# Four of the eight V copies of chunks 0 to 2 moved from SyncE's DMA queue to ScalarE's

**Profile.** How to read it: one execution, slowest core, us unless ns; L and a number is a source line. 1 busy time by engine, 2 the same in 40 slices (tenths; PEclk the granted TensorE clock), 3 DMA queues, 4 the chain that set the end, 5 groups by cost and what they waited for, 6 DMA issues and landing times.

```text
span 423.8 us, 10248 instructions; the slowest of 8 cores (415.3 to 423.8 us)
## 1 busy us (share of the span) xinstructions
PE 370.9 (88%) x4223; PEld 296.3 (70%) x4223; DVE 260.1 (61%) x591; ACT 224.1 (53%) x344; POOL 148.6 (35%) x102
## 2 busy tenths in 40 slices
PE   0878999987999997999999999899999988586675
PEld 0734678875778686777778787677778777475674
DVE  5846899866167485968158586976324334675423
ACT  3532878667927406465927415576838265755000
POOL 1012439116854306325754307235927044000000
PEclk9989999998999999899999999999999999999989
DMA  7999000114597862783796953973784893999975
GB/s 217 296 334 325 11 0 2 56 36 134 126 250 204 271 188 73 248 257 108 227 270 193 302 159 123 274 240 131 202 183 146 201 211 95 226 272 231 317 272 225
DMA packets 35024, 80.87 MB, mean 191 GB/s; under 512 B 4929, under 2 KB 21314, under 8 KB 31394
## 3 DMA queue, kind: packets, MB, share of 16 engines
q1 hardware_dynamic: 34402, 79.63, 65.0%
q10 hardware_dynamic: 576, 0.59, 0.6%
HBM read 21.94 MB, written 18.87 MB: 96 GB/s over the span
## 4 chain that ended last, share of the span: by engine, by line
PE 22%; ACT 13%; DMA 10%; DVE 10%; SPq 7%; issue 7%; POOL 5%; ACTq 0%; DVEq 0%
PE pcd L1386 10%; ACT big L527 6%; DMA vv<-hl 5%; SPq L348 4%; DMA big<-big 4%; ACT hl L540 3%; SPq L321 3%; POOL hl L470 3%; DVE big L1056 3%; PE pab L1268 3%; DVE mx L865 3%; POOL xs L487 2%; PE pab L1269 2%; PE pab L1270 2%; DVE big L1068 2%
## 5 line engine op out<-in xcount | busy, mean ns | idle before, releaser
L1386 PE MATMUL pcd<-vv,k_h 64*64 64x288 f16 x1664 | 83.6, 292 | 9.4 <-DVE big L1068 7.1
L487 POOL TENSOR_TENSOR xs<-big,xs 128x480 fp32r<-128x480 f32 (+1 forms) x60 | 70.2, 1199 | 57.6 <-ACT xs L558 57.6
L470 POOL TENSOR_TENSOR hl<-big,hl 128x1152 f16<-128x1152 f32 x24 | 55.4, 2315 | 93.5 <-ACT hl L540 92.5
L1068 DVE SCALAR_TENSOR_TENSOR big<-pcd,kout,big 128x576 f32<-128x576 f32 x64 | 51.6, 812 | 39.5 <-PE pcd L1386 39.4
L1268 PE MATMUL pab<-fh,dynh 128*128 128x480 f32 (+1 forms) x180 | 72.0, 400 | 2.0 <-DVE fl L1039 1.7
L1270 PE MATMUL pab<-fh,dynl 128*128 128x480 f32 (+1 forms) x180 | 69.2, 385 | 0.0
L1269 PE MATMUL pab<-fl,dynh 128*128 128x480 f32 (+1 forms) x180 | 69.1, 384 | 0.0
L1386 PE MATMUL pcd<-vv,k_l 64*64 64x288 f16 x832 | 65.3, 291 | 2.6 <-issue 2.5
L527 ACT ACTIVATE big<-big,b_t,s_t 128x1152 f32<-128x1152 f32 x32 | 42.8, 1337 | 41.5 <-DMA big<-big 34.7
L1386 PEld LDWEIGHTS pcd<-vv,k_h 64*64 64x64 f16 x1664 | 49.4, 107 | 20.2 <-issue 10.0
L1056 DVE SCALAR_TENSOR_TENSOR big<-pcd,cols,big 128x480 f32<-128x480 f32 (+1 forms) x80 | 51.3, 695 | 10.0 <-PE pcd L1270 10.0
(11 more groups left out here) (158 smaller groups left out, 562.0 us busy)
## 6 DMA issues: line engine op xcount, KB each, us to landing
big<-big SPq DMA_DIRECT2D x124, 144.0 KB, 3.3
out<-big SPq DMA_DIRECT2D x15, 1152.0 KB, 5.6
vv<-hl SPq DMA_DIRECT2D x96, 156.5 KB, 4.3
big<-x SPq DMA_DIRECT2D x12, 1152.0 KB, 9.7
big<-x SPq DMA_DIRECT2D x8, 576.0 KB, 10.1
xs_half<-hl SPq DMA_DIRECT2D x16, 156.5 KB, 5.7
big<-kw SPq DMA_DIRECT2D x1, 2048.0 KB, 30.6
fh_half<-fl_half SPq DMA_DIRECT2D x8, 156.5 KB, 6.5
```

The costliest lines, as they stand in the source:

```text
L470: pool.tensor_tensor(hl_data(n, c, g, 1), x_planes(n, c, g).rearrange("p (q a w) -> p q a w", q=2, w=HW), hl_data(n, c, g, 0), ALU.subtrac ...
L487: pool.tensor_tensor(xs_natural(1, n, i), by_plane(x_tile(n, c, t)), f32(xs_natural(0, n, i)), ALU.subtract).then_inc(xs_lo, 1)
L1068: vec.scalar_tensor_tensor(out=dst, in0=acc, scalar=kout[:, 2:3], in1=dst, op0=ALU.mult, op1=ALU.add).then_inc(out_done, 1)
L1386: ins = pe.matmul(acc, w_[64 * h:64 * h + 64, p, tap, :], v[64 * h:64 * h + 64, j, low, rows, kc:kc + HW], start=tap == 0 and term == 0, s ...
```

**Old kernel.**

| | us |
|---|---|
| time, median of 3 runs | 423.68 (422.89 to 427.30) |
| the profiled execution's own time | 425.56 |
| its span, slowest core | 423.8 |
| spans of the eight cores | 415.3 to 423.8 |
| PE matmul busy | 370.9 (88%) |
| DVE busy | 260.1 (61%) |
| ACT busy | 224.1 (53%) |
| POOL busy | 148.6 (35%) |
| DMA queue of SP, share of 16 engines | 65.0% |

**Task.**

```python
def _L0_conv_ref(x, Wc, bc, Wkk, bkk, Wck, bck, b_ad, Wf, bf):
    f = relu(einsum('oc,nchw->nohw', Wc, x) + bc)            # "a": 512 -> 128 channels
    gs = stack([g_kern, sk])                                 # from means and 16x16 maxima of x
    dynW = relu(einsum('oj,ncjkl->nockl', Wck, gs) + bck)    # a 3x3 kernel per image
    y = vmap(conv_one)(f, dynW) + b_ad                       # "b": 3x3, 128 -> 128
    return einsum('oc,nchw->nohw', Wf, y) + bf               # "c": 128 -> 512

def _L1_conv_ref(x, kernels, batch_size):                    # "d": 32 groups of 16 channels, 3x3
    return conv_general_dilated(x, kernels, window_strides=(1, 1), padding='SAME',
                                feature_group_count=batch_size)

x = x + _L0_conv_ref(_gn(x), ...)     # x: (32, 512, 48, 48) float32; _gn: group norm, 32 groups
x = x + _L1_conv_ref(_gn(x), kernels, 32)
```

**Change tried.** In steps 1 to 3, the four DMAs of the upper planes (g = 1) of chunks 0, 1 and 2 are no longer issued by SP: `copy_v` returns at once for them. ACT issues the same four DMAs, on its own queue, at three fixed places of its order, after waiting for the low part of both halves (`hl_lo`) and for the `d_pair`s that read the V buffer before. Chunk 3 and all copies of the last image stay on SP.

```diff
             def copy_v(n, c, g):
+                if g == 1 and n < N - 1 and c < Q - 1:
+                    return
                 sp.wait_ge(hl_lo, 2 * (n * Q + c) + g + 1)
...
+            def copy_v_upper(n, c):
+                act.wait_ge(hl_lo, 2 * (n * Q + c) + 2)
+                reached(act, d_mm, n * PAIRS + (c - 2 + 1) * PER_CHUNK)
+                if n == 0 and c == 0:
+                    act.wait_ge(act_moments, 4)
+                if n == 0 and c == 1:
+                    act.wait_ge(f_lo, NT)
+                for h in range(2):
+                    for cr in (2, 3):
+                        lo = GUARD + cr * 2 * WINDOW - PITCH * (cr % 2) - cr // 2
+                        act.dma_start(v_at(n, c)[64 * h + cr:64 * h + 64:4, :, :, :].rearrange("p j s m -> p j (s m)"),
+                                      hl_at(n, c)[h::2, lo:lo + 2 * WINDOW]).then_inc(v_in[c][1], 16)
...
                 y_high(n, 0)
+                copy_v_upper(n - 1, 0)
                 x_high(n, (14, 15))
                 high_half(n - 1, 1, 0)
                 high_half(n - 1, 1, 1)
                 x_high(n, (16, 17))
+                copy_v_upper(n - 1, 1)
                 f_high(n, 3)
...
                 for c in range(Q):
                     square(n, c, 0)
+                copy_v_upper(n - 1, 2)
                 f_high(n, 4)
```

**Estimate beforehand.** The prediction took PE to bound the kernel where the change acts. Three stalls of about 1 us, plus 0.5 for `f_high`, less 1 for T copies, gave about +2.5 us: 426.0 us, range 421.5 to 431.0.

**Effect.** Slower: a run takes 3.9% more time than it did.

The changed kernel takes 441.13 us (median of 4 runs, 440.06 to 442.16) against 425.49 us for the kernel before beside it. The ratio is 1.0386, with a 95% interval of 1.0333 to 1.0439: 3.9% slower, or about 16 us. In some executions of either kernel the cores of one die show a lower granted clock and take some per cent longer; the ratios leave these out (one of 432.43 us before), and the last experiment compares cores 4 to 7 alone, which kept 0.97 or more in its runs.

A forecast was written before the change was run, and what follows sets the result against it.

The forecast's parts named there:

- PE bounds the middle of the steps, and freeing SP cannot help there.: Middle of step 2: PE is busy 52.76 of 53.00 us, so freeing SP cannot shorten the step.
- ACT's issues end about 2 us later than SP's did, and the load of x slips ahead of the copies.: Chunk 0, step 2: last issue near 212.6 instead of 210.6 us; SP's next load some 2 us earlier, ahead of the copies.
- The copies then land so that PE stalls 0.5 to 2 us, three stalls of about 1 us.: First matmuls reading V, due at 215.87 us in step 2: copies land at 216 to 218, three stalls of about 1 us.
- A stall costs its own length.: In the sum, the three PE stalls of about 1 us each were counted with nothing added behind them.
- Behind chunk 1, `f_high` (the high part of the first layer's result) is late by under 1 us, and that is all.: Behind chunk 1: `f_high` comes under 1 us later, entered in the sum as 0.5 us.
- SP's earlier T copies give back about 1 us.: T copies on SP's queue go out earlier, worth perhaps 1 us in all, subtracted in the sum.

The follow-up runs named there:

- the last experiment: Loads of chunks 0, 1 and 2 of images 2 and 3 cut to 128 of 2304 columns in both kernels: 416.1 us with the change, 411.8 without.

**Why the prediction was wrong.**

The measured 441.13 us lie well outside the predicted range of 421.5 to 431.0.

The main cause of the slower time is the order of transfers that the change gives up. With one queue, SP issued the V copies first and the loads of the next image behind them; with four of the eight on ACT's queue, SP runs on and its loads go out ahead of them. PE then stalls at the first matmuls that read the V copies of chunk 0 (the first pair): in the two steps that load x these stalls, with the lower clock behind them, put 6.6 and 6.8 us on PE's mean lag, which ends at 15.9. With the loads of chunks 0 to 2 of images 2 and 3 cut to 128 of 2304 columns, the change costs 4.3 us instead of 15.6 (cores 4 to 7). And with the load put ahead of the upper four copies of chunk 0 on SP alone, no V copy on ACT, the kernel before becomes 1.46% slower, about 6 us. The reverse, the copies on ACT's queue with SP's load held back until they are issued, was not run.

Point by point:

- *PE bounds the middle of the steps, and freeing SP cannot help there.* Right: no step became shorter.
- *ACT's issues end about 2 us later than SP's did, and the load of x slips ahead of the copies.* Right. In step 2 the last issue ends 6.8 us after SP's first copy of the chunk, where it had been 4.9, and the load goes out at 214.97, ACT's first copy at 215.84.
- *The copies then land so that PE stalls 0.5 to 2 us, three stalls of about 1 us.* This step failed. The copies landed 8.3 us after their last issue in step 2, where before it had been 2.8, and PE waited 4.8 us there and 5.7 in step 1. The prediction took 5.1 us for the landing, from four copies on ACT's queue in a stretch without a load of x, and never priced the load itself, 1,152 KB: its records ran from 216.2 to 222.0 us, and none of ACT's copies had a record before 220.4. With 8.3 for 5.1 its own sum (last issue near 212.6) has the copies land at 220.9, 5.0 us after the first pair was due at 215.87. Where no big load is in the way the step holds: step 3, which loads no x, has 1.3 us, and with the loads of chunks 0 to 2 cut the three stalls are 0.3, 1.8 and 1.3 (core 4).
- *A stall costs its own length.* The sum takes this for granted, and for the long stalls it is not so: behind the 5.7 us stall in step 1 TensorE was granted 0.50 of its clock (1.2 GHz of 2.4) from 124 to 128 us, where the same matmuls had 1.00. The mean lag grew from 3.9 to 5.9 us over the first two pairs of step 1 and from 11.2 to 13.2 in step 2, and did not grow behind the 1.3 us stall of step 3.
- *Behind chunk 1, `f_high` (the high part of the first layer's result) is late by under 1 us, and that is all.* In the changed kernel PE lost almost nothing here (0.2 us for the low parts of x), but it was late already. With chunk 0 back on SP's queue and only chunks 1 and 2 on ACT's, the kernel still took 434.27 us, ratio 1.0168, and PE waited 4.6 us for the low parts of x behind chunk 1 in step 1. There the last of chunk 1's copies, issued just behind a load, took 11.5 us to land. So it is luck that this step's 0.5 us did no harm in the sum: it does not measure what moving chunk 1 costs.
- *SP's earlier T copies give back about 1 us.* Not seen; the wait that hangs on the last of them grew. The T copies of chunk 3 (the residual in output layout) go out when a store has landed, in step 2 of the kernel before 9.3 us after its issue; in the changed kernel it is 11.3, with ACT's copies of chunk 2 in part ahead of the store instead of behind it. PE's waits for the chain behind them, ahead of a `c_tile`, went from 4.3 to 8.1 us on the slowest core. That chunk 2's place is the reason is read from the traces and was not tried by itself.

ACT's own 22 us of issuing (36 issues of about 0.6 us) by itself accounts for no more than the 4.3 us left over, as it is in the kernel with the loads cut as well. What part of these is ACT's later issue and what part the T copies beside it stays open, and so does what the later issue adds where the loads are in the way.

The Trainium skill, in "DMA: Bandwidth & Descriptors", section "Issuing engines are not separate DMA queues", says that transfers started by different engines run on the same 16 DMA engines, and that issuing from several saves only the time of issuing. The trace agrees: 2.4 us of issuing per place left SP, the two queues shared the engines with 58.3 and 42.3% from 220 to 226 us, and the copies of chunk 0 took 8.3 us to land instead of 2.8.

**What to carry to other kernels.**

In this kernel one queue's order acted as a priority. Before a part of its transfers is moved to another engine, look at what the freed queue will issue next, and price the moved transfers as standing behind the largest load in it. Issue a transfer that PE waits for ahead of a load that nothing needs soon: behind it the copies took 8 us to land on either queue. Read the landing time in the stretch concerned, not the median over the run (5.0 us here, against 8.4 in that stretch), and reckon a stall of several microseconds on PE with the lower clock behind it (about 2 us more behind the stalls of 5.7 and 4.8 us here, nothing behind one of 1.3).

**What the runs showed of the hardware.**

A second queue did not let the small copies pass a load that had been issued 0.9 us ahead of them. Between 216 and 220 us of step 2 the 16 DMA engines moved 151 records, all of SP's queue. ACT's first record came at 220.4 us, 4.6 us after its first issue at 215.84, where SP's first copy of the chunk, issued at 212.50, had its first record after 1.1 us. From 220 to 226 us the queues shared (42.3 and 58.3% of the engines). The Trainium skill, in "DMA: Bandwidth & Descriptors", section "Queues, rings and completion order", says that each DMA engine goes round the queues that have work and finishes a whole packet of several descriptors of one before it turns to the next. The sharing after 220 us agrees with going round; whether the 3.5 us of waiting before it are the turn of one packet of the load, the trace does not tell, as it does not show which records made up a packet.
